# The V projection of two heads in one stream of 256-column matmuls

### Which function is being tuned?

```python
h = layernorm(x)                                   # x: 4 x 2048 x 2048
q, k, v = h @ Wq, h @ Wk, h @ Wv                   # each 2048 x 2048
scores = einsum('bthd,bshd->bhts', q, k) * tril    # masked scores are 0, not -inf
attn = softmax(scores / sqrt(2048))
x = x + layernorm(einsum('bhts,bshd->bthd', attn, v) @ Wo)
x = x + layernorm(ffn(layernorm(x)))               # silu(gate) * up, ternary weights, 8192 wide
```

### Which lines change?

V of heads 2p and 2p+1 is computed together: the moving operand is 256 columns of `wv` (128 of either head) where it was 128, with the same weights out of `h_T`. One bank then holds two token tiles of both heads, and VectorE (for the first two heads ScalarE) copies it with two instructions, one for each head. The pieces are planned for a pair of heads: Q (8) and K (16) of the even head, V of both (32), Q (8) and K (16) of the odd head; a V piece is half the depth of one token tile. The two suffix sums lie just before the last piece of the first and of the second Q unit of the odd head. All pieces end at step 348 instead of 356. There are four buffers of V, and one of `wv`.

```diff
-    LE = NE - NH - 4
+    LE = NE - NH - 12
...
     def piece(pc):
-        h, r = divmod(pc, NP)
-        for kind, first in (("k", 24), ("v", 8), ("q", 0)):
+        pair, r = divmod(pc, 2 * NP)
+        for first, kind, h in ((64, "k", 1), (56, "q", 1), (24, "v", 0), (8, "k", 0), (0, "q", 0)):
             if r >= first:
-                return h + 2, kind, (r - first) // 4, (r - first) % 4
+                return 2 * pair + 2 + h, kind, (r - first) // 4, (r - first) % 4
...
     def suffix_first(pc):
         h, kind, b, qtr = piece(pc)
-        return (kind, b, qtr) == ("k", 1, 0)
+        return h - 1 + b if kind == "q" and h % 2 == 1 and qtr == 3 else None
+    def v_at(h):
+        return Vb[(h % 4) if h < H - 2 else (2, 0)[h - (H - 2)]]
...
         for pc_ in pieces(e_):
-            if suffix_first(pc_):
-                unit["u", piece(pc_)[0]] = len(unit)
+            if suffix_first(pc_) is not None:
+                unit["u", suffix_first(pc_)] = len(unit)
             if piece(pc_)[3] == 3:
                 h_, kind_, b_, _ = piece(pc_)
                 unit[kind_, h_, b_] = len(unit)
...
             def copy_v(h, b):
                 n = unit["v", h, b]
                 v.wait_ge(pj, n + 1)
-                v.tensor_copy(Vb[h % 3][:, 4 * b * vw:4 * (b + 1) * vw].rearrange("p (c n) -> p c n", n=vw)[:, :, 0:128],
-                              bank_of(n).rearrange("p (c n) -> p c n", n=128)).then_inc(ev, 1)
+                for k in (0, 1):
+                    ins = v.tensor_copy(v_at(h + k)[:, 2 * b * vw:2 * (b + 1) * vw].rearrange("p (c n) -> p c n", n=vw)[:, :, 0:128],
+                                        bank_of(n).rearrange("p (c k n) -> p k c n", c=2, k=2)[:, k])
+                ins.then_inc(ev, 1)
...
-                for dc in range(DC):
-                    ins = t.matmul(bank_of(n)[:, (c % 4) * 128:(c % 4 + 1) * 128], h_Tv[:, dc, c * 128:(c + 1) * 128],
-                                   wv[h % 2][:, dc * 128:(dc + 1) * 128],
-                                   start=(dc == 0 and c % 4 == 0), stop=(dc == DC - 1), skip_group_check=True)
+                for dc in dcs:
+                    if c == 0 and dc % 8 == 0:
+                        t.wait_ge(wv_in[dc // 8], 16 * (h // 2 + 1))
+                    ins = t.matmul(bank_of(n)[:, (c % 2) * 256:(c % 2 + 1) * 256], h_Tv[:, dc, c * 128:(c + 1) * 128],
+                                   wv[:, dc * 256:(dc + 1) * 256],
+                                   start=(dc == 0 and c % 2 == 0), stop=(dc == DC - 1), skip_group_check=True)
...
                     if kind == "v":
-                        proj_v(h, 4 * b + qtr)
+                        proj_v(h, 2 * b + qtr // 2, range(qtr % 2 * 8, qtr % 2 * 8 + 8))
```

More of the change, by code:

```diff
@@ L80, in groups, with pairs @@
         return np.ascontiguousarray(a.transpose(2, 1, 0, 3)).reshape(par.NGRP, 128, -1)
+    def pairs(Wm):
+        a = Wm.reshape(DC, 128, DC // 2, 256)
+        return np.ascontiguousarray(a.transpose(2, 1, 0, 3)).reshape(DC // 2, 128, 2 * D)
     def halves(Wm):
@@ L84, in host_layouts @@
     return (colmajor(Wq), colmajor(Wk),
-            groups(Wv),
+            pairs(Wv),
             halves(Wo),
@@ L106, in build_program @@
     WkL = nc.dram_tensor("WkL", [DC, 128, D], F32, kind="ExternalInput").ap()
-    WvR = nc.dram_tensor("WvR", [H, 128, D], F32, kind="ExternalInput").ap()
+    WvR = nc.dram_tensor("WvR", [H // 2, 128, 2 * D], F32, kind="ExternalInput").ap()
     WoR = nc.dram_tensor("WoR", [2, 128, DC * hD], F32, kind="ExternalInput").ap()
@@ L152, in build_program @@
           for i, d in enumerate((2 * kw, 2 * kw + vb, 3 * kw + 2 * vb))]
-    wv = [at(arena_d_h, f"wv{i}", (128, D), BF16, delta=3 * kw + 3 * vb + 2 * i * D) for i in (0, 1)]
+    Vb += [at(arena_bc_h, "Vb3", (128, TT * vw), BF16, delta=half_b + 8 * D - vb)]
+    wv = at(arena_d_h, "wv", (128, 2 * D), BF16, delta=3 * kw + 3 * vb)
     x2 = [at(arena_d_h, f"x2_{i}", (128, D), F32, delta=4 * i * D) for i in range(4)]
@@ L316, in build_program @@
         for h_ in (0, 1):
-            unit[kind_, h_, b_] = len(unit)
+            if kind_ == "v":
+                unit["v", 0, 2 * b_ + h_] = len(unit)
+            else:
+                unit[kind_, h_, b_] = len(unit)
     unit["u", 0], unit["u", 1] = len(unit), len(unit) + 1
@@ L471, in _, with ld_wv @@
             g.dma_start(out=identb_b[:, :], in_=identb_in[:, :]).then_inc(i_in, 16)
-            for h in (0, 1):
-                g.dma_start(out=wv[h], in_=WvR[h]).then_inc(wv_in[h], 16)
+            def ld_wv(pair):
+                for half in (0, 1):
+                    g.dma_start(out=wv[:, half * D:(half + 1) * D],
+                                in_=WvR[pair][:, half * D:(half + 1) * D]).then_inc(wv_in[half], 16)
+            ld_wv(0)
             g.wait_ge(l1_mv, 2)
@@ L486, in _ @@
                 g.dma_start(out=wq[h % 2], in_=WqL[h]).then_inc(wq_in[h % 2], 16)
-                g.wait_ge(pj, unit["v", h - 2, 3] + 1)
-                g.dma_start(out=wv[h % 2], in_=WvR[h]).then_inc(wv_in[h % 2], 16)
                 g.wait_ge(pj, unit["k", h - 2, 3] + 1)
                 g.dma_start(out=wk[h % 2], in_=WkL[h]).then_inc(wk_in[h % 2], 16)
+                if h % 2 == 0:
+                    g.wait_ge(pj, unit["v", h - 2, 7] + 1)
+                    ld_wv(h // 2)
             def ld_wo(half, q):
@@ L500, in _ @@
             ld_wo(0, 0)
+            g.wait_ge(pv, NH * (H - 4))
             ld_wo(0, 1)
@@ L660, in _ @@
             v.wait_ge(l1_xn, TT)
-            for i in range(3):
+            v.wait_ge(l1_tr, 2 * TT)
+            for i in range(4):
                 v.memset(Vb[i].rearrange("p (c n) -> p c n", n=vw)[:, :, 128:129], 1.0).then_inc(v1s, 1)
@@ L699, in _ @@
                     h, kind, b, qtr = piece(pc)
-                    if suffix_first(pc):
-                        copy_u(h)
+                    if suffix_first(pc) is not None:
+                        copy_u(suffix_first(pc))
                     if qtr == 3 and kind == "q":
@@ L954, in ev1, with copy_v @@
                              psT[i % 2][1].rearrange("p (j t) -> p j t", j=8), AF.Identity).then_inc(l1_ev[1], 1)
-            def copy_v(h, b):
-                n = unit["v", h, b]
+            def copy_v(b):
+                n = unit["v", 0, b]
                 s.wait_ge(pj, n + 1)
-                s.activation(Vb[h][:, 4 * b * vw:4 * (b + 1) * vw].rearrange("p (c n) -> p c n", n=vw)[:, :, 0:128],
-                             bank_of(n).rearrange("p (c n) -> p c n", n=128), AF.Identity).then_inc(va, 1)
+                for k in (0, 1):
+                    ins = s.activation(Vb[k][:, 2 * b * vw:2 * (b + 1) * vw].rearrange("p (c n) -> p c n", n=vw)[:, :, 0:128],
+                                       bank_of(n).rearrange("p (c k n) -> p k c n", c=2, k=2)[:, k], AF.Identity)
+                ins.then_inc(va, 1)
             def absum(tiles):
@@ L978, in _ @@
                 if i in (3, 7, 11):
-                    for h in (0, 1):
-                        copy_v(h, i // 4)
+                    copy_v(i // 4 * 2)
+                    copy_v(i // 4 * 2 + 1)
             absum((1,))
-            for h in (0, 1):
-                copy_v(h, 3)
+            copy_v(6)
+            copy_v(7)
             absum((3,))
@@ L1131, in proj, with proj_v @@
                     ins.then_inc(pj, 1)
-            def proj_v(h, c):
-                n = unit["v", h, c // 4]
-                if c % 4 == 0:
+            def proj_v(h, c, dcs):
+                n = unit["v", h, c // 2]
+                if c % 2 == 0 and dcs[0] == 0:
                     free(n)
-                    if c == 0:
-                        t.wait_ge(wv_in[h % 2], 16 * (h // 2 + 1))
-                for dc in range(DC):
-                    ins = t.matmul(bank_of(n)[:, (c % 4) * 128:(c % 4 + 1) * 128], h_Tv[:, dc, c * 128:(c + 1) * 128],
-                                   wv[h % 2][:, dc * 128:(dc + 1) * 128],
-                                   start=(dc == 0 and c % 4 == 0), stop=(dc == DC - 1), skip_group_check=True)
-                if c % 4 == 3:
+                for dc in dcs:
[4 more added lines that the diff above has]
+                                   start=(dc == 0 and c % 2 == 0), stop=(dc == DC - 1), skip_group_check=True)
+                if c % 2 == 1 and dcs[-1] == DC - 1:
                     ins.then_inc(pj, 1)
@@ L1150, in suffix @@
                 free(n)
-                t.wait_ge(*copied["v", h, 3])
+                t.wait_ge(*copied["v", h - h % 2, 7])
                 for c in range(TT):
                     ins = t.matmul(bank_of(n)[0:QT, 0:vw], U_b[:, (c % QT) * QT:(c % QT + 1) * QT],
-                                   Vb[h % 3][:, c * vw:(c + 1) * vw],
+                                   v_at(h)[:, c * vw:(c + 1) * vw],
                                    start=(c == 0), stop=(c == TT - 1), skip_group_check=True)
@@ L1170, in tiles_v @@
                 t.wait_ge(l1_ev[1], i + 1)
-                for h in (0, 1):
```

(15 more changed lines are left out.)

### What does the profiler show before the change?

The page is one execution under the profiler, slowest core; times in us unless marked ns, Lnnn a source line. Parts: engine busy times, 40 slices in busy tenths (PEclk is TensorE's granted clock), DMA queues, the critical chain, the costliest instruction groups (busy, mean ns, idle before and its releaser), DMA issues.

```text
span 2272.5 us, 39379 instructions; the slowest of 8 cores (2265.5 to 2272.5 us)
## 1 busy us (share of the span) xinstructions
PE 2190.9 (96%) x14535; PEld 1188.4 (52%) x14776; DVE 1048.7 (46%) x1510; ACT 1314.3 (58%) x1523; POOL 155.1 (7%) x296
## 2 busy tenths in 40 slices
PE   5999999999999999999999999999999999999996
PEld 4666776667666644544444444444444444444443
DVE  5644454455544457644444445444443213232335
ACT  4644444444444433866666666666666666666684
POOL 0000000000000000100000000000000000000020
PEclk9999999999999999999999999999999999999998
DMA  9798888788888575877767777677774454545487
GB/s 252 195 271 243 231 233 235 238 227 244 239 229 244 140 165 166 265 242 235 241 228 244 249 232 250 232 249 229 235 231 151 138 158 138 166 144 164 146 239 256
DMA packets 105149, 489.26 MB, mean 215 GB/s; under 512 B 11720, under 2 KB 11736, under 8 KB 79360
## 3 DMA queue, kind: packets, MB, share of 16 engines
q1 hardware_dynamic: 63360, 331.38, 45.7%
q0 software_dynamic: 41600, 155.34, 25.4%
HBM read 503.45 MB, written 16.78 MB: 229 GB/s over the span
## 4 chain that ended last, share of the span: by engine, by line
PE 89%; DVE 3%; DMA 3%; issue 2%; ACT 2%; SPq 0%; DVEq 0%; ACTq 0%; POOL 0%; POOLq 0%
PE R L1327 39%; PE R L1387 16%; PE R L1128 15%; PE R L1141 10%; PE R L1224 3%; PE R L1211 2%; PE R L1272 2%; DMA fs<-DownR 1%; DMA arena_x<-xs 1%; DVE bst L824 1%; PE R L1243 1%; PE R L1153 1%; PE R L1110 0%; PE R L1231 0%; DVE ast L798 0%
## 5 line engine op out<-in xcount | busy, mean ns | idle before, releaser
L1327 PE MATMUL R<-h_T,tt 128*128 128x512 bf16 x3951 | 866.3, 379 | 4.3
L1327 PEld LDWEIGHTS R<-h_T,tt 128*128 128x128 bf16 x4032 | 394.3, 98 | 475.1
L995 ACT ACTIVATE strip<-R 128x512 bf16<-128x512 f32 (+3 forms) x384 | 183.4, 489 | 401.0 <-DVE R L674 281.0
L1141 PE MATMUL R<-wv,arena_a 128*128 128x128 bf16 x4096 | 257.7, 220 | 22.4 <-ACT arena_a L953 14.5
L1141 PEld LDWEIGHTS R<-wv,arena_a 128*128 128x128 bf16 x4096 | 242.8, 99 | 31.9 <-issue 21.7
L1128 PE MATMUL R<-arena_a,wk 128*128 128x512 bf16 x986 | 241.1, 380 | 6.3 <-DVE Kb L616 2.4
L1014 ACT ACTIVATE tt<-fs,s_up 128x1024 bf16<-128x1024 f32 x126 | 143.7, 1141 | 137.9 <-PE R L1327 137.9
L766 DVE TENSOR_TENSOR tt<-tt,G_b 128x1024 bf16<-128x1024 bf16 x126 | 87.3, 693 | 173.3 <-ACT G_b L1017 173.3
L766 DVE TENSOR_TENSOR tt<-tt,strip 128x1024 bf16<-128x1024 bf16 x126 | 87.2, 692 | 143.9 <-ACT strip L1017 143.9
L1128 PEld LDWEIGHTS R<-arena_a,wk 128*128 128x128 bf16 x1024 | 97.6, 98 | 100.7 <-issue 7.4
L1086 ACT ACTIVATE silu_t<-R,s_up 128x1024 bf16<-128x1024 f32 x64 | 71.3, 1114 | 127.8 <-PE R L1327 127.8
(11 more groups left out here) (209 smaller groups left out, 2492.0 us busy)
## 6 DMA issues: line engine op xcount, KB each, us to landing
arena_x<-DownR SPq DMA_DIRECT2D x64, 1024.0 KB, 9.0
fs<-UpL SPq DMA_DIRECT2D x126, 512.0 KB, 5.3
fs<-GateL POOLq DMA_DIRECT2D x126, 512.0 KB, 7.0
arena_x<-UpL SPq DMA_DIRECT2D x32, 1024.0 KB, 7.0
arena_x<-GateL SPq DMA_DIRECT2D x32, 1024.0 KB, 7.4
abx<-UpL SPq DMA_DIRECT2D x32, 1024.0 KB, 7.3
abx<-GateL SPq DMA_DIRECT2D x32, 1024.0 KB, 7.7
fs<-DownR SPq DMA_DIRECT2D x64, 512.0 KB, 3.8
```

Of the source, the lines that this page charges most:

```text
L995: s.activation(pst[e % 4][:, 0:nt * 128], bank[e % 3][:, 0:nt * 128], AF.Exp).then_inc(sx, 1)
L1141: ins = t.matmul(bank_of(n)[:, (c % 4) * 128:(c % 4 + 1) * 128], h_Tv[:, dc, c * 128:(c + 1) * 128], wv[h % 2][:, dc * 128:(dc + 1) * 128] ...
L1327: ins = t.matmul(reg[:, t0:t1], w_t[:, dc * 128:(dc + 1) * 128], h2_Tv[:, dc, t0:t1], start=(dc == 0 and t0 % 512 == 0), stop=(dc == DC - ...
```

### How fast was the old version?

| What | Value |
|---|---|
| Time, median of 3 runs | 2272.41 us (2271.64 to 2274.75) |
| Profiled execution | 2274.01 us, span of its slowest core 2272.5 us |
| TensorE, VectorE, ScalarE busy | 96%, 46%, 58% of the span |
| V projection, L1141 | 4096 matmuls of 128 columns, 257.7 us busy, mean 220 ns of one |
| Exponential, L995 | 384 instructions, mean 489 ns |
| Mask, L674 | 256 instructions, mean 295 ns |
| Sum of absolute values, L850 in the page's count | 64 instructions, mean 2279 ns |
| 200 to 400 us of the trace | TensorE busy 194.98 us, granted clock 1.00 |
| TensorE's waits for VectorE copies `Kb`, `Vb`, `vsufT`, 150 to 830 us | on the order of 0.5 to 3.9 us each group of waits, none longer than 1.1 us |

### What was expected?

The prediction took TensorE to bound the attention stage. Its terms, -6 for width, +11.5 for gaps, -2 for old K waits and +1.5 for steps without pieces, made 5 us more: 2277.5 us, range 2270 to 2284.

### Did it help?

New time over old: 1.0092, so slower.

The changed kernel is slower: median 2307.65 us of 15 executions, 2274.81 us of 15 before. Four of the 15 executions, and five of those before, fell in a slower state of the chip that strikes either kernel; the rest took 1.0092 times the kernel before (95% interval 1.0065 to 1.0119). In four of these remaining 11, the profiled one among them, one pair of cores (0 and 1, or 2 and 3) ends some 23 to 35 us after the rest, at a mean granted clock of 0.98; in the trace this pair runs at 0.81 for 158 us, from 68 to 226 us of the span. Such an execution was seen of the kernel before too (2294.46 us, in a later set), so the change is not needed for it; whether it makes them more frequent stays open. The seven executions in which all cores kept it took 2283.45 to 2288.10 us, against 2271.64 to 2275.78 us before: 12 us more by their means, 0.5%.

The account below looks back on a forecast made before the run.

Parts of the forecast that it names:

- TensorE bounds the attention stage: Attention stage: TensorE is busy in 194.98 of 200 us, so what it saves or idles reaches the end almost in full.
- The width saves 6 us: V projection: 4096 matmuls at 56 ns become 2048 at about 109 ns, 6 us less, 4 to 8.
- no suffix sum lies between: Odd head's Q units: each reuses a V or Q bank with no suffix sum's work between, so TensorE waits for copies.
- About 1.1 us per gap: Bank waits before Q units in seven pairs: 14 x 1.1 less 9 x 0.45, about 11.5 us more.
- The old K waits that go: K units sharing a bank, formerly with a suffix sum between: their waits go and give back some 2 us.
- Eight more steps without pieces: Steps left without projection pieces, bound by masks (295 ns) and exponentials (489 ns): 1 to 2 us more.

### Why the prediction had the side right and the size wrong

The change multiplies V of two heads in one stream of 256 columns and, to do so, orders the projections by pairs of heads. It made a core at full clock 12 us slower, where 5 us were predicted. **The main cause is the new order of the units, not the width: 14 waits of TensorE for a PSUM bank whose copy VectorE has not finished, which cost about 14 us in the attention stage.** With both suffix sums moved ahead of the odd head's second Q unit and nothing else altered, that stage (first to last score matmul) fell from 696.5 to 697.0 us to 683.0 us, and the kernel was level with the one before (1.0003 times, 0.9979 to 1.0026). The step of the prediction that failed is the price of these waits, 11.5 us for what measured about 14 us, and beside it 2 us that were to be given back and were not.

- **TensorE bounds the attention stage, so what it idles reaches the end.** Right. 10.3 of the 12 us between the mean spans lie between the first and the last score matmul (697.0 against 686.7 us), and removing the waits gave all of the 14 us back.

- **The width saves 6 us, 4 to 8.** Right in mechanism and nearly in size. With two 128-column matmuls again in place of each wide one, the attention stage took 701.7 us against 696.5 us: the width is worth 5.2 us there. By the starts of groups, 128 columns cost 56 ns and 256 columns 109 ns; the 220 ns that the page gives as the mean of one matmul say nothing on this. The Trainium skill ("TensorE: Matmul & The Clock Gate", Part 1, on why the measured gap is 56 ns and not 53.3) puts about 2.5 ns on each matmul beside its columns at full clock; an estimate by that page, for the 1792 matmuls saved in the seven pairs, is 4.5 us, and the 5.2 us measured are a little more, 2.9 ns each. In stage one the width was worth nothing that shows: with narrow V there alone the attention stage took 696.9 us, and the cores 2275.7 to 2282.6 us against 2277.5 to 2284.0 us.

- **With two banks the first Q stands in the bank of the last V, the second Q in that of the first, and no suffix sum lies between.** Right: every core's trace has seven waits for V's copy and seven new ones for Q's, on core 4 of 0.4 to 1.1 us of idle time each. With the sums moved, all 14 were gone.

- **About 1.1 us per gap, 0.45 us less in 9 of 14: 11.5 us.** This is the term that was sized too low; it measured about 14 us. A gap without other work is 1.29 us for V and 1.18 us for Q, since the next matmul starts not at once but 0.15 to 0.25 us after the copy's end. The prediction left next to nothing for that: its delays and copies, 0.27 + 0.75 us and 0.27 + 0.85 us, already make 1.07 us on average. Nine gaps do have a step's scores and values between, as the plan said, and these hide 0.2 to 0.7 us each, 0.4 us on average: 7 x 1.29 + 7 x 1.18 - 9 x 0.4 = 13.7 us. The idle time that the profile lists for these waits (6.3 + 5.0 us) is smaller, because it counts from the end of the last matmul in the pipeline, not from when the next one could have started.

- **The old K waits that go give back 2 us.** Wrong: most of them stayed. Waits for K's copy were 3.0 us before and 2.3 us after, and 2.4 us with the sums moved. They have nothing to do with the suffix sum: each stands 1.3 to 3.5 us ahead of the transposes of a finished head (L1163 before, L1189 after), a unit that is numbered earlier than the unit in work and so shifts its bank to that of the unit just ended. It is the same mechanism as in the new gaps, where the suffix sum is the unit numbered earlier. In the timeline of TensorE after, core 4:

```profile
402.81 1.89 PE L1154 MATMUL R<-arena_a,wk 128*128 128x512 bf16 x8 [0.55 <-DVE Kb L637]
...
404.98 0.61 PE L1189 MATMUL R<-identb_b,tdn 128*128 128x128 bf16 x8
```

  The first row is such a wait, the second the unit that shifted the banks; the kernel before has the same pair at 307.19 (0.94 us) and 308.50 us on core 0. V and Q units meet it too: all waits ahead of transposes together, whichever copy ended them, were 7.9 us on that core before and 6.8 us on core 4 after, so about 1 us was given back.

- **Eight more steps without pieces cost 1 to 2 us.** Not taken apart by a run, but not contradicted. With the sums moved, the stage took 683.0 us; adding the 5.2 us of the width gives 688.2 us, 1.5 us over the 686.7 us before. In this rest lie the eight steps, the 1 us given back, and whatever VectorE's 56 more copies cost. TensorE's waits for the exponential rose from 1.1 to 3.5 us on core 4, 3.1 us of them behind the last piece, which speaks for the steps.

The sum with these terms is -5.2 + 13.7 + 1.5 = 10.0 us in the attention stage, for 10.3 us measured; as the 1.5 us are themselves a rest between runs, the agreement bears out the 13.7 us and not the 1.5. Against it, the prediction (5 us more) had about 2 us too little in the gaps, 2 us too little in what is given back and added (-0.5 us for +1.5), and 1 us too much in the width: three errors to the same side. The other 2 us of the 12 lie ahead of the stage and behind it, and no run explains them.

The measured ratio of 1.0092, 21 us by the means, is more than these 12 us, because it also holds four executions with a pair of cores slowed for 158 us, for which the prediction has no term. In the profile of the changed kernel these are cores 0 and 1; the busy time of core 0 by stretches (columns: PE, PEld, DVE, ACT, POOL, then the granted clock, DMA share, GB/s; the slow stretch begins at 68 us):

```profile
50.00:100.00 50.00, 47.06 (x348) 30.85 (x349) 31.08 (x63) 30.02 (x41) 3.18 (x6) 0.88 0.82 240
100.00:150.00 50.00, 48.84 (x298) 27.97 (x300) 21.98 (x35) 21.76 (x29) 3.17 (x6) 0.81 0.68 163
150.00:200.00 50.00, 48.55 (x341) 33.59 (x344) 21.83 (x41) 17.70 (x30) 0.53 (x1) 0.81 0.73 217
200.00:300.00 100.00, 95.75 (x708) 62.06 (x717) 48.81 (x87) 40.78 (x69) 3.16 (x6) 0.95 0.78 221
300.00:400.00 100.00, 96.13 (x744) 64.28 (x758) 50.60 (x93) 42.43 (x71) 3.16 (x6) 1.00 0.82 230
```

TensorE was as busy as in the same stretch of the kernel before, where core 4 had a clock of 1.00. The kernel before, too, was seen with two cores at a mean clock of 0.98 and 2291 to 2293 us, so the change is not needed for it. Whether the change makes it more frequent was not settled. Counted over the executions that enter the ratios, such a pair showed in 5 of 18 executions of the changed kernel and in 1 of 38 of the kernel before; over all kernels with wide V in stage one in 6 of 32, over all with narrow V there in 1 of 58. That speaks for a link, perhaps with the width in stage one, but this grouping was made with the counts in view, and wide V in stage one alone showed none in 3.

### What carries over to other kernels?

With two PSUM banks in turn, other work has to lie between any two units of the same bank, about as long as the bank takes to be handed back: when a change renumbers units, walk the list of them and look for every pair that has lost what stood between. Price such a gap from when the next matmul could have started, had the bank been free, to when it does start (1.2 to 1.3 us here for a copy of 0.75 us), not by the copy. And price a wider matmul by the distance between starts: 256 columns for twice 128 saved 3 ns in 112, so that one careless gap eats what some 400 wide matmuls save.

### What was not expected of the hardware?

- A matmul that waits for VectorE's copy starts 0.15 us (copy of Q) to 0.25 us (copy of V) after the copy's recorded end; and a copy starts 0.28 us after the last matmul of its unit could have given way to another.
- Two copies of 256 columns, 422 ns each, take 0.76 us in a row, hardly more than the 0.69 us of one of 512 columns.
- The granted clock can be 0.81, between TensorE's two levels of 1.2 GHz (0.5) and 2.4 GHz (1.0), on two of eight cores for 158 us in the middle of unbroken work. The Trainium skill ("TensorE: Matmul & The Clock Gate", Part 1) knows a limiter that takes a whole die to thirteen sixteenths of the clock while dense work lasts; the level agrees, but here cores 0 and 1 alone were held, cores 2 and 3 stayed at a mean of 0.99, and it ended while the work went on.
